# Graph attention with routed experts: statistics finished on GpSimd, the negated mask built earlier, the base addition on ScalarE

**Profile.** One profiled execution on the slowest core, in us unless ns is written; L12 is line 12 of the kernel. 1 busy time (PEld: TensorE's weight loads), 2 busy tenths in 40 slices (PEclk: granted clock), 3 DMA queues, 4 the chain that ended last, 5 costly groups with the idle time before them and its releaser, 6 DMA issues. The chain is left out here.

```text
span 1513.3 us, 37872 instructions
## 1 busy us (share of the span) xinstructions
PE 1382.6 (91%) x9726; PEld 1244.0 (82%) x9727; DVE 1236.5 (82%) x3736; ACT 974.3 (64%) x2002; POOL 987.7 (65%) x951
## 2 busy tenths in 40 slices
PE   6999999999999999999999999389999999999992
PEld 5878877887887788788778878289999999999991
DVE  5899999999999999889989988767777776666671
ACT  4666666657656665665666566267777777777771
POOL 3345556556555665655656565778888888888886
PEclk9999999999999999999999999689999999999996
DMA  7624434433433343343343332289898889888875
GB/s 237 211 96 133 140 113 134 134 114 126 140 128 116 128 137 123 121 146 118 120 135 127 126 121 94 84 191 153 148 148 150 150 141 143 144 143 144 143 107 63
DMA packets 146290, 203.09 MB, mean 134 GB/s; under 512 B 14326, under 2 KB 103305, under 8 KB 146249
## 3 DMA queue, kind: packets, MB, share of 16 engines
q0 software_dynamic: 52560, 75.73, 27.9%
q1 hardware_dynamic: 93508, 126.77, 27.6%
q10 hardware_dynamic: 182, 0.15, 0.0%
HBM read 110.12 MB, written 92.48 MB: 134 GB/s over the span
## 5 line engine op out<-in xcount | busy, mean ns | idle before, releaser
L1298 POOL DMA_INDIRECT out_rows<-y,token x270 | 423.6, 1569 | 90.7 <-issue 46.8
L430 POOL DMA_INDIRECT rows_dram<-rows,slot x256 | 253.6, 990 | 79.5 <-issue 78.5
L398 POOL TENSOR_TENSOR rstd<-var_eps,minus_half 128x4 f32<-128x4 f32 x64 | 66.1, 1034 | 313.7 <-DVE x L895 187.8
L510 ACT ACTIVATE qk_hi<-bank,bias_qkv 128x512 fp32r<-128x512 f32 x128 | 88.1, 688 | 162.5 <-PE bank L1016 162.5
L1433 PE MATMUL bank<-xT_hi,now 128*128 128x256 f32 x540 | 164.1, 304 | 0.0
L545 ACT ACTIVATE prob<-prob,neg_max 128x512 f32<-128x512 f32 x128 | 93.1, 727 | 96.3 <-DVE neg_max L808 96.3
L1435 PE MATMUL bank<-xT_hi,now 128*128 128x256 f32 x540 | 152.6, 283 | 0.0
L1433 PE MATMUL bank<-w_hi,h_hi 128*128 x540 | 152.5, 282 | 0.0
L1434 PE MATMUL bank<-xT_lo,now 128*128 128x256 f32 x540 | 152.1, 282 | 0.0
L1434 PE MATMUL bank<-w_lo,h_hi 128*128 x540 | 152.0, 281 | 0.0
L1435 PE MATMUL bank<-w_hi,h_lo 128*128 x540 | 151.5, 281 | 0.0
(11 more groups left out here) (213 smaller groups left out, 4781.6 us busy)
## 6 DMA issues: line engine op xcount, KB each, us to landing
xrow<-rows_dram SPq DMA_DIRECT2D x135, 272.0 KB, 3.3
adj_t<-in_adj SPq DMA_DIRECT2D x32, 1024.0 KB, 5.4
x_norm<-in_x SPq DMA_DIRECT2D x32, 512.0 KB, 4.0
x_res<-in_x SPq DMA_DIRECT2D x32, 512.0 KB, 3.4
out_rows<-x SPq DMA_DIRECT2D x32, 512.0 KB, 2.9
out_rows<-y,token POOLq DMA_INDIRECT x270
w_lo<-in_L_ffn_w SPq DMA_DIRECT2D x16, 256.0 KB, 6.1
rows_dram<-rows,slot POOLq DMA_INDIRECT x256, 2.4
```

The source lines that it names most:

```text
L430: pool.indirect_dma_start(rows_dram, bass.IndirectOffsetOnAxis(ap=slot[:, q, k, t:t + 1], axis=0), rows[:, q, t, :], None).then_inc(scatte ...
L1298: pool.indirect_dma_start(out, bass.IndirectOffsetOnAxis(ap=token[:, s, t:t + 1], axis=0), y[:, s, t, :], None, compute_op=ALU.add).then_i ...
```

**Old kernel.**

- median of 3 runs: 1511.66 us (1510.57 to 1511.87)
- time of the profiled execution: 1515.0 us
- its span: 1513.3 us
- TensorE clock granted, mean: 0.98
- PE busy: 1382.6 us, 91% of the span
- PEld busy: 1244.0 us, 82%
- DVE busy: 1236.5 us, 82%
- POOL busy: 987.7 us, 65%
- ACT busy: 974.3 us, 64%

**Reference program.**

```python
# x: (32, 512, 256), adj: (32, 512, 512) of zeros and ones, everything float32
def layernorm(x):                       # over the last axis
    return (x - mean(x)) / sqrt(var(x) + 1e-5)

def gnn(x, mask):
    v, q, k = (relu(x @ W + b) for W, b in ((Wv, bv), (Wq, bq), (Wk, bk)))
    scores = q @ k.T                    # 512 x 512 for each graph
    att = softmax(scores * mask - 9e15 * (1 - mask), axis=2)
    return relu((att @ v) @ Wo + bo)

def ffn(tokens):                        # 8 experts, the best two for each token
    probs = softmax(tokens @ router_w.T)
    rw, re = top_k(probs, 2); rw = rw / max(rw.sum(-1), 1e-12)
    out = tokens
    for e in range(8):
        out = out + combine[:, e] * (gelu(tokens @ w1[e] + b1[e]) @ w2[e] + b2[e])
    return out

x = x + gnn(layernorm(x), adj)          # x1 in the kernel
x = x + ffn(layernorm(x))               # base = x1 + layernorm(x1), then the weighted experts
```

**Change tried.** VectorE stops at the mean and variance (`mv`). GpSimd now makes `var_eps` and `neg_mean` at the head of `root`, and for the second normalisation also `rstd_plus = rstd + 1`. `neg_of_mask(g + 1)` moves from behind `root("1", g + 2)` to behind `write_ids(g - 1)`, ahead of the wait for `x1`. The base is no longer a tensor addition on GpSimd; ScalarE makes it in place, in four activations for each graph, as `x1 * (1 + rstd) + norm_bias`, behind `route_in(g - 1)`, and for the last graph at the end of its attention stage.

```diff
@@ gpsimd_attention: root
-                        pool.wait_ge(read, g)
+                        wait_apart(pool, read, g)
+                    pool.tensor_scalar(var_eps[n][:], mv[n][:, :, 1], 1.0, EPS, ALU.mult, ALU.add)
+                    pool.tensor_scalar(neg_mean[n][:], mv[n][:, :, 0], -1.0, 0.0, ALU.mult, ALU.add).then_inc(root_step[n], 1)
+                    wait_apart(pool, root_step[n], 2 * g + 1)
                     pool.tensor_tensor(rstd[n][:], var_eps[n][:], minus_half[:], ALU.pow).then_inc(root_step[n], 1)
-                    pool.wait_ge(root_step[n], g + 1)
+                    if n == "2":
+                        if not early(g, 1):
+                            wait_apart(pool, base_ready, g)
+                        wait_apart(pool, root_step[n], 2 * g + 2)
+                        pool.tensor_scalar(rstd_plus[:], rstd[n][:], 1.0, 1.0, ALU.mult, ALU.add)
+                    pool.wait_ge(root_step[n], 2 * g + 2)
                     pool.tensor_tensor(norm_bias[n][:], neg_mean[n][:], rstd[n][:], ALU.mult).then_inc(rstd_ready[n], 1)
@@ gpsimd_attention: base is gone
-                def base(g, q):
-
-                    pool.wait_ge(x1_ready, 2 * g + 2)
-                    pool.wait_ge(xn2_ready, g + 1)
-                    pool.tensor_tensor(x1[:, q], x1[:, q], rows[:, q, :, 0:D], ALU.add).then_inc(base_ready, 1)
@@ gpsimd_attention: graph
                     if last:
                         scatter(g - 2, 1 - q)
-                    elif not first:
-                        base(g - 1, q)
                     if not last:
+                        neg_of_mask(g + 1)
                         wait_apart(pool, x1_ready, 2 * g + 2)
                     if load_after:
                         root("1", g + 2, xn_ready)
-                    if not last:
-                        neg_of_mask(g + 1)
@@ gpsimd_attention: the end
                 write_ids(G - 1, 1, G // 2 - 1)
-                base(G - 2, 0)
                 scatter(G - 2, 0)
                 scatter(G - 1, 1)
-                base(G - 1, 1)
@@ scalar_attention: graph
                         route_in(g - 1)
                     if last:
                         route_logits(g - 1)
+                    if not first:
+                        base(g - 1, q)
+                    if last:
                         return
                     qk(g + 1, 0)
@@ scalar_attention
+                def base(g, q):
+
+                    act.wait_ge(xn2_ready, g + 1)
+                    for t in range(T):
+                        i = act.activation(x1[:, q, t, :], x1[:, q, t, :], ACT.Identity, bias=norm_bias["2"][:, t:t + 1],
+                                           scale=rstd_plus[:, t:t + 1])
+                    i.then_inc(base_ready, 1)
@@ scalar_attention: the end
                 route_exp(G - 1)
+                base(G - 1, 1)
@@ vector_attention: norm_stats
-                    wait_apart(dve, stats_step[n], 2 * g + 1)
+                    wait_apart(dve, stats_step[n], g + 1)
+                    if not first:
+                        wait_apart(dve, rstd_ready[n], g)
                     for t in range(T):
                         i = dve.bn_aggr(mv[n][:, t, :], st[n][:, t, :])
-                    i.then_inc(stats_step[n], 1)
-                    if not first:
-                        dve.wait_ge(rstd_ready[n], g)
-                    dve.wait_ge(stats_step[n], 2 * g + 2)
-                    dve.tensor_scalar(neg_mean[n][:], mv[n][:, :, 0], -1.0, None, ALU.mult)
-                    dve.tensor_scalar(var_eps[n][:], mv[n][:, :, 1], EPS, None, ALU.add).then_inc(var_ready[n], 1)
+                    i.then_inc(var_ready[n], 1)
```

More of the change, by code:

```diff
@@ L159, in build_program @@
             rstd = {n: sb(ph, f"rstd{n}", [P, T], F32) for n in "12"}
+            rstd_plus = sb(ph, "rstd_plus", [P, T], F32)
             norm_bias = {n: sb(ph, f"norm_bias{n}", [P, T], F32) for n in "12"}
```

**After the run.** Change in run time: -2.9%.

| | before | after |
|---|---|---|
| median | 1511.76 us (1510.57 to 1512.83, 4 runs) | 1467.74 us (1466.06 to 1469.68, 4 runs) |
| ratio | | 0.9709, 95% interval 0.9693 to 0.9726 |
| span of the profiled execution | 1513.3 us | 1465.9 us |
| TensorE clock granted, mean | 0.98 | 0.978 |

What follows compares the result with a forecast made beforehand. TensorE was taken to bound the attention stage, waiting only for VectorE's qk_lo. 30 graphs at 1.66 us are 50 us, taken as 47 with the transition; 1511.7 less 47 is 1465 us, range 1458 to 1480.

Steps and rivals of the forecast that it cites:

- The bound and the gap: Attention stage: TensorE is the bound and waits only for VectorE's last qk_lo, 1.66 us before each graph's scores.
- The size: Attention stage: nearly all of the 1.66 us gap closes, in 30 graphs 50 us.
- the forecast 47: Whole kernel: 47 us gained, transition included, from a sum of 50 us, as graphs splitting expert weights may give some back.
- Which part does it: VectorE's queue before qk_lo: taking neg_mean and var_eps away, with neg_mask moved, makes VectorE's part some 1.8 us shorter.
- What was added: Attention stage: ScalarE's four activations, 2.07 us, fit into 3.51 us idle; GpSimd's slack holds an estimated 0.7 us of short operations.
- The transition: From attention stage to experts: the order gets about 1 us shorter, as an estimate; the expert stage stays.
- The way to be slower: Late second normalisation: ScalarE's base pushes qk_hi, 0.4 us more for each of 31 graphs, about 1524 us; slower chance 0.03.

**Why the prediction was right in its time, and which of its steps missed.**

The forecast was 1465 us (1458 to 1480), the measurement 1467.74 us.

**The main cause.** The kernel got 44 us faster because VectorE's `neg_mean`, an instruction over 128x4 elements in front of `qk_lo`, no longer stands still while GpSimd builds `neg_mask`. It took 1.61 us beside `neg_mask` and 0.17 us otherwise, and TensorE stood 1.66 us before each graph's scores for the last `qk_lo`. A kernel in which VectorE executes every instruction as before, and only `neg_mask` runs earlier and the base is made on ScalarE, took 1471.02 us beside 1512.9: `neg_mean` fell from a mean of 894 ns to 171 ns, the gap to 0.23 us. That is 41.9 us of the gain without taking any work from VectorE.

**The bound and the gap.** Read rightly: TensorE bounds the attention stage, and its only wait there (44.9 us in 27 graphs) is for VectorE's `qk_lo`. In the kernel after that wait is gone; 3.1 us of others remain between 100 and 900 us.

**The size.** 30 graphs at 1.66 us are 50 us. The traces show the attention stage 48.2 us shorter. The gain between the medians is 44.0 us, while the span of the profiled executions shrank by 47.4: the profiled execution of the kernel before took 1515.0 us, 3.2 us above its median, and that of the kernel after 1467.6. So the 3 us that the gain lies below the forecast 47 are no larger than the spread of the runs, and no part of the sum can be named for them.

**Which part does it.** The prediction put the gain down to the two instructions leaving VectorE, with the moved `neg_mask` named beside it and given no price of its own. Here the account was too simple. The three parts depend on each other. Alone, the moved statistics gave 1492.35 us, the moved `neg_mask` 1500.8, the base on ScalarE 1512.59 (no gain), each beside 1512.48. Moved alone, `neg_mask` pushed the base addition against the other `neg_mean`, which then took 0.92 us; the base on ScalarE, worthless by itself, takes that long operation away, and the two together gave 1471.02.

With `neg_mask` left in its old place and the rest changed, the kernel took 1494.07 us: at the faster pace the eight scatters behind it were issued too late, and TensorE waited 24.4 us in 15 graphs for the second normalisation, which may not overwrite the rows before the scatter has landed. In each of the 14 graphs with such a wait on GpSimd, the 1 MB load of the next `adj_t` was issued 0.06 to 0.42 us before the last scatter, which then landed 4.2 to 4.9 us behind its issue, in place of 1.1 to 3.0 us in the others. In one of them the last scatter's issue ended at 605.03 us, the rows could have been written at 607.58, and were at 610.56; with a landing 3.0 us behind the issue the wait would have been some 0.5 us, as an estimate. So the late issue cost most of this, very likely, by meeting the load; no run separates the two.

Once VectorE's hold-up is gone, moving the two instructions themselves is worth 6.1 us of TensorE's waits in the trace; the times, 1471.02 and 1467.74 us with overlapping intervals of their ratios, don't separate it. Statistics and mask moved together, with the base left on GpSimd, were not run, so that the base's part is shown only for a VectorE that keeps its two instructions.

**What was added.** The forecast was that the base fits into ScalarE's idle time. Right: it takes 2.09 us where 3.51 us were idle, and 1.61 us stay idle before `qk_hi`. The short operations of GpSimd ahead of the second normalisation were put at 0.7 us; between 440 and 515 us, from the root's start to the application it took 2.51 to 2.63 us in place of 1.62 to 1.64, so 0.9 to 1.0 us more. That GpSimd's slack would hold this was right too, but only because `neg_mask` left the front of the scatter; the prediction did not price that.

**The transition.** The estimate that the order at the transition to the experts gets 1 us shorter was wrong: from the last `x1` to the table of the experts it took 23.75 us before and 23.66 after. GpSimd lost the addition of 2.35 us there, but its root took 2.46 us in place of 1.56 from its start to the application, and the application itself 3.28 us in place of 2.18; what lengthened the application was not tested.

**The way to be slower** (a late second normalisation, and behind it the base pushing `qk_hi`, 1524 us) did not come. Where that normalisation was late, with `neg_mask` left in its old place, the base still fitted: it began at 614.51 us, took 2.08 us, and 1.55 us stayed idle before `qk_hi`. TensorE's wait for the normalised rows came first. So this rival had the path of the loss wrong as well.

**The mechanism of the hold-up.** The held operations ended with GpSimd's or shortly behind it: `neg_mean` 0.03 us behind the end of `neg_mask`, and in the kernel with the mask moved alone 0.03 us behind the end of the base addition; the residual, 128x512 elements from two SBUF tensors, took 2.21 us in place of 0.69 and ended 0.55 us behind the addition. A cast over 128x8 elements in the kernel before took 2.02 us in place of 0.17 and ended 0.03 us behind the base addition of the transition. Operations with one operand in PSUM (`qk_lo`, 0.69 us in the middle of `neg_mask`) were not held, nor was `bn_stats` (1.37 us for four of them, beside `neg_mask` in the kernel after as beside the base addition in the one before), nor the 128x4 reciprocal `row_inv` (0.17 us beside `neg_mask`), though both its tensors lie in SBUF. So not every small operation from SBUF to SBUF is held. I had guessed, for the test, that a `neg_mean` with a second tensor operand would escape; it took 1.58 us, and the kernel 1513.2 us beside 1512.48. The Trainium skill, page "SBUF — State Buffer", section "Who interferes with whom", tells of a pair of SBUF ports that VectorE and GpSimd share, taken for a whole instruction; by it a VectorE instruction with two SBUF inputs contends with a GpSimd instruction that reads SBUF, as one in a two-port mode (`tensor_scalar` can be in one) does. By that rule both forms of `neg_mean` can be held, and the traces agree: 1.61 and 1.58 us. GpSimd work that does not read SBUF was not tried.

**What to carry to other kernels.**

When a tiny VectorE operation has a long mean time, look at its single executions beside GpSimd's timeline: if it ends when a long GpSimd operation ends, its cost is that operation's place, and moving the GpSimd work to a stretch in which VectorE reads PSUM or makes statistics can be worth nearly as much as taking the instruction away (here 41.9 us, with the base made on ScalarE as well, beside 44.0 us for the full change). Moving one long operation may push another into the same collision, and a shorter period uses up slack elsewhere and lets transfers meet that did not meet before, so price the parts of such a change together; a part that gains nothing alone (the base on ScalarE, 1512.59 beside 1512.48 us) can be needed by the others.

**What was unexpected of the hardware.**

- An operation over 4 elements for each partition can stand for as long as a GpSimd operation over 2048 runs, 1.61 us in place of 0.17, and giving it a second SBUF tensor operand in place of the constant alone changes nothing (1.58 us).
- The hold-up also takes large operations: the residual of 128x512 took 2.21 us in place of 0.69. A subtraction with an operand in PSUM took its usual 0.69 us in the middle of `neg_mask`, and 0.68 us beside the base addition.
- A scatter of eight indirect DMAs keeps GpSimd for 10 us (1.26 us from issue to issue). With `neg_mask` left in front of it and the rest of the change made, it landed 1.1 to 3.0 us behind its last issue in 16 of 30 graphs, but 4.2 to 4.9 us behind it in each of the 14 in which a 1 MB load had been issued just before its last DMA; the wait for it then held the next write to its source tile for some 3 us (2.98 us in one graph), and TensorE waited 24.4 us in 15 graphs.
